# Seven block products in place of eight for gate and up, with the sums put back into PSUM

**Profile.** How to read it: one execution, slowest core, us unless ns; L and a number is a source line. 1 busy time by engine, 2 the same in 40 slices (tenths; PEclk the granted TensorE clock), 3 DMA queues, 4 the chain that set the end, 5 groups by cost and what they waited for, 6 DMA issues and landing times.

```text
span 427.5 us, 6261 instructions
## 1 busy us (share of the span) xinstructions
PE 418.3 (98%) x1862; PEld 345.0 (81%) x1862; DVE 230.9 (54%) x357; ACT 178.8 (42%) x322; POOL 90.9 (21%) x86
## 2 busy tenths in 40 slices
PE   4999999999999999999999999999999999999997
PEld 2888888888888888888888888888888888888885
DVE  3687575566664458645475344435445444454444
ACT  2645434434433355353346344343443344334434
POOL 3206999999950000000001000000000000000000
PEclk8899999999999999999999999999999999999999
DMA  7733243211111121111114121121111111112002
GB/s 175 268 124 148 73 137 134 55 56 37 49 62 37 48 63 37 38 37 37 38 39 136 37 73 37 37 73 38 37 53 58 37 49 61 37 44 67 14 0 98
DMA packets 17227, 28.59 MB, mean 67 GB/s; under 512 B 2096, under 2 KB 8640, under 8 KB 16960
## 3 DMA queue, kind: packets, MB, share of 16 engines
q1 hardware_dynamic: 16384, 26.62, 19.6%
q0 software_dynamic: 416, 1.06, 1.1%
q10 hardware_dynamic: 416, 0.79, 0.5%
HBM read 26.36 MB, written 2.10 MB: 67 GB/s over the span
## 4 chain that ended last, share of the span: by engine, by line
PE 97%; DMA 1%; DVE 1%; issue 0%; ACT 0%; POOLq 0%
PE gate L663 11%; PE gate L665 11%; PE gate L664 11%; PE up L663 11%; PE up L664 11%; PE up L665 11%; PE acc L663 10%; PE acc L665 10%; PE acc L664 10%; DMA logits<-cond 1%; PE acc L706 1%; PE acc L709 1%; PE acc L705 1%; PE up L740 0%; PE gate L740 0%
## 5 line engine op out<-in xcount | busy, mean ns | idle before, releaser
L476 DVE SCALAR_TENSOR_TENSOR hidden<-gelu,pair_weight,up 128x512 f32<-128x512 f32 x96 | 71.7, 747 | 152.0 <-PE up L665 140.4
L338 ACT CAST h_high<-hidden 128x512 fp32r<-128x512 f32 x96 | 59.8, 623 | 121.2 <-DVE hidden L476 121.2
L332 ACT ACTIVATE gelu<-gate 128x512 f32<-128x512 f32 x96 | 57.4, 598 | 101.9 <-PE gate L665 101.8
L483 DVE TENSOR_TENSOR h_low<-hidden,h_high 128x512 fp32r<-128x512 f32 x96 | 75.0, 781 | 22.8 <-ACT h_high L338 21.5
L663 PE MATMUL gate<-x_high,gu_high 128*128 128x512 f32 x192 | 75.4, 393 | 4.7 <-DVE x_low L549 4.7
L665 PE MATMUL gate<-x_high,gu_low 128*128 128x512 f32 x192 | 75.2, 392 | 0.0
L664 PE MATMUL gate<-x_low,gu_high 128*128 128x512 f32 x192 | 75.2, 392 | 0.0
L663 PE MATMUL up<-x_high,gu_high 128*128 128x512 f32 x192 | 75.2, 392 | 0.0
L664 PE MATMUL up<-x_low,gu_high 128*128 128x512 f32 x192 | 75.0, 391 | 0.0
L665 PE MATMUL up<-x_high,gu_low 128*128 128x512 f32 x192 | 75.0, 390 | 0.0
L663 PE MATMUL acc<-h_high,dn_high 128*128 128x512 f32 x192 | 74.8, 390 | 0.0
(11 more groups left out here) (113 smaller groups left out, 323.3 us busy)
## 6 DMA issues: line engine op xcount, KB each, us to landing
gu_raw<-w_gate_up SPq DMA_DIRECT2D x48, 256.0 KB, 2.7
dn_raw<-w_down SPq DMA_DIRECT2D x48, 128.0 KB, 2.0
g<-mix SPq DMA_DIRECT2D x2, 2048.0 KB, 7.9
x<-xT SPq DMA_DIRECT2D x2, 512.0 KB, 10.8
outT<-y POOLq DMA_DIRECT2D x4, 256.0 KB, 3.4
outT<-y SPq DMA_DIRECT2D x4, 256.0 KB, 2.1
x<-xT ACTq DMA_DIRECT2D x1, 512.0 KB, 10.1
m<-mask SPq DMA_DIRECT2D x2, 256.0 KB, 7.2
```

The costliest lines, as they stand in the source:

```text
L332: act.activation(gelu[:, t, :], gate[t][:], ACT.Gelu_apprx_tanh).then_inc(gelu_done, 1)
L338: act.copy(h_high[:, slot, t, :], hidden[:, t, :]).then_inc(hh_done, 1)
L476: dve.scalar_tensor_tensor(hidden[:, t, :], gelu[:, t, :], pair_weight[:, bass.ds(p, 1)], up[t][:], ALU.mult, ALU.mult).then_inc(h_done, 1)
L483: dve.tensor_tensor(h_low[:, slot, t, :], hidden[:, t, :], h_high[:, slot, t, :].bitcast(F32), ALU.subtract).then_inc(hl_done, 1)
```

**Timings so far.**

| | before |
|---|---|
| median of 3 runs | 428.77 us |
| span of the profiled execution | 427.5 us |
| TensorE busy (matmuls) | 418.3 us, 98% (1862) |
| VectorE busy | 230.9 us, 54% |
| ScalarE busy | 178.8 us, 42% |
| GpSimd busy | 90.9 us, 21% |
| TensorE in the chain that ended last | 97% |

**Reference program.**

```
def _gemma_mlp(x, gate_w, up_w, down_w):
    g = jnp.einsum('bsh,hi->bsi', x, gate_w)
    u = jnp.einsum('bsh,hi->bsi', x, up_w)
    return jnp.einsum('bsi,ih->bsh', jax.nn.gelu(g, approximate=True) * u, down_w)
...
x = x + _L0_cond_ref(...)   # shared expert + two weighted experts per batch
x = x + _L1_cond_ref(...)   # x W_base + bias + a low-rank term mixed by cond
x = x + _L2_cond_ref(...)   # x times a masked mixture of 8 matrices + bias
x = x + _L3_cond_ref(...)   # the same again
```

**Change tried.** The two halves of the tokens and the two outputs, gate and up, together are a 2 by 2 block product over the two feature blocks. Chunks 0 and 1 keep the eight products. From chunk 2 on seven products of sums of blocks are made (Strassen's identity in a form with shared sums). The sums of the weight blocks (four 128 by 128 blocks per chunk) are made by GpSimd, the sums of the x blocks once per batch. Four of the products add into a PSUM bank that already holds another product or a sum: ScalarE copies bank x into bank y ahead of the fourth product and copies two banks out to p7 and t0; VectorE adds t0 into banks w and z, and makes c22, the up output of the second half, from z and p7. ScalarE now splits seven weight blocks per chunk where it split four, and GpSimd, not VectorE, makes their low parts.

All loops are unrolled into straight-line programs. The gate and up weights have three buffers (before: two). The mixture of the third layer moves from GpSimd to VectorE, one matrix per chunk, in chunks 3 to 18; that of the second layer stays on GpSimd, in chunks 1 to 16. The sums and splits of the second batch's x stand in chunks 5 and 8 to 14. The fold of the later layers stands in chunks 26 to 37, one step per chunk, and the first batch's final product in chunks 38 to 41.

The core of the new program (`c` is the chunk, `fast(c)` counts chunks from the third on):

```diff
+            def gate_up_sums(c):
+                s = c % WS
+                pool.wait_ge(gu_in[s], 16 * (c // WS + 1))
+                step(pool.tensor_tensor(gu_raw[:, s, E1:E3 + 1, :], gu_raw[:, s, U1:G0 + 1, :],
+                                        gu_raw[:, s, U0:U0 + 1, :].to_broadcast([P, 2, P]), ALU.subtract))
+                step(pool.tensor_tensor(gu_raw[:, s, E2, :], gu_raw[:, s, E1, :], gu_raw[:, s, G0, :], ALU.add))
+                pool.tensor_tensor(gu_raw[:, s, E4, :], gu_raw[:, s, G1, :], gu_raw[:, s, E2, :], ALU.subtract
+                                   ).then_inc(gusum_done, 1)
...
+                pool.tensor_tensor(gu_low[:, s, 1:8, :], gu_raw[:, s, 1:8, :], gu_high[:, s, 1:8, :].bitcast(F32),
+                                   ALU.subtract).then_inc(gul_done, 1)
...
+            x_sums_of(0)
+            gate_up_sums(PLAIN)
+            for c in range(ALL):
+                if PLAIN <= c + 2 < ALL:
+                    gate_up_low(c + 2)
+                if PLAIN < c + 3 < ALL:
+                    gate_up_sums(c + 3)
...
+            def seed_y(c):
+                act.wait_ge(p1_done, fast(c))
+                if c == PLAIN:
+                    act.wait_ge(hid_done[1], PLAIN)
...
+                act.copy(bank_y[:], bank_x[:]).then_inc(seed_done, 1)
+            def take_p7(c):
+                act.wait_ge(p7_done, fast(c))
+                if c > PLAIN:
+                    act.wait_ge(c22_done, fast(c) - 1)
+                act.copy(p7[:], bank_w[:]).then_inc(p7_out, 1)
+            def take_t0(c):
+                act.wait_ge(p6_done, fast(c))
+                if c > PLAIN:
+                    act.wait_ge(z_seeded, fast(c) - 1)
+                    act.wait_ge(w_seeded, fast(c) - 1)
+                act.copy(t0[:], bank_y[:]).then_inc(t0_out, 1)
...
+            for c in range(ALL):
+                if c > 0:
+                    gelu_step(c - 1, 1)
+                if c >= PLAIN:
+                    seed_y(c)
+                if c > 0:
+                    hidden_high(c - 1, 1)
+                if c == 1:
+                    for n in (1, 2, 3):
+                        split_sum(0, n)
+                if c >= PLAIN:
+                    take_p7(c)
+                    take_t0(c)
+                    if c + 2 < ALL:
+                        gate_up_high(c + 2)
+                gelu_step(c, 0)
+                down_high(c)
+                if c == 0:
+                    split_sum(0, 0)
+                hidden_high(c, 0)
+                if c < PLAIN:
+                    gate_up_high(c + 2)
+                n = c - NEXT_X_FROM
+                if 0 <= n < 3:
+                    for t in range(HALVES):
+                        act.wait_ge(x1_in[t], 16)
+                    split_x(1, (R1, R2, R3)[n], xblock(1, (0, 1, 1)[n], (0, 0, 1)[n]))
+                elif 3 <= n < 7:
+                    split_sum(1, n - 3)
+                later_layers(c)
...
+            def recombine(c):
+                dve.wait_ge(t0_out, fast(c))
+                dve.wait_ge(p7_out, fast(c))
+                dve.tensor_tensor(bank_w[:], bank_w[:], t0[:], ALU.add).then_inc(w_seeded, 1)
+                dve.wait_ge(p5_done, fast(c))
+                dve.tensor_tensor(bank_z[:], bank_z[:], t0[:], ALU.add).then_inc(z_seeded, 1)
+                dve.wait_ge(z_seeded, fast(c))
+                dve.tensor_tensor(c22[:], bank_z[:], p7[:], ALU.add).then_inc(c22_done, 1)
...
+            for c in range(ALL):
+                if c > 0:
+                    hidden_step(c - 1, 1)
+                    hidden_low(c - 1, 1)
+                if c == 1:
+                    for n in (1, 2, 3):
+                        split_sum(0, n)
+                if c >= PLAIN:
+                    recombine(c)
+                hidden_step(c, 0)
+                down_low(c)
+                if c == 0:
+                    split_sum(0, 0)
+                if c == CHUNKS:
+                    x1(0, 0)
+                hidden_low(c, 0)
+                if c == CHUNKS:
+                    x1(0, 1)
+                if c == PLAIN + 1:
+                    router_weights()
+                if c == SUMS_AT:
+                    for t in range(HALVES):
+                        dve.wait_ge(x1_in[t], 16)
+                    seventh_sum(1)
+                if MIX3_FROM <= c < MIX3_FROM + BATCHES * GROUPS:
+                    mix_third((c - MIX3_FROM) // BATCHES, (c - MIX3_FROM) % BATCHES)
+                n = c - NEXT_X_FROM
+                if 0 <= n < 3:
+                    split_x(1, (R1, R2, R3)[n], xblock(1, (0, 1, 1)[n], (0, 0, 1)[n]))
+                elif 3 <= n < 7:
+                    split_sum(1, n - 3)
+                later_layers(c)
...
+            for c in range(PLAIN, ALL):
+                gate_up_ready(c)
+                pe.wait_ge(gelu_done[0], c)
+                if c == BIAS_AT + 1:
+                    pe.wait_ge(bias_done, BATCHES)
+                product_of(bank_x, G0, R1, c, True, False).then_inc(p1_done, 1)
+                if c in (PLAIN, CHUNKS):
+                    pe.wait_ge(xbl_done, 8 if c == PLAIN else 15)
+                pe.wait_ge(hid_done[0], c)
+                product_of(bank_w, E3, R7, c, True, False).then_inc(p7_done, 1)
+                pe.wait_ge(gelu_done[1], c)
+                product_of(bank_z, E1, R5, c, True, False).then_inc(p5_done, 1)
+                pe.wait_ge(seed_done, fast(c))
+                product_of(bank_y, E2, R6, c, False, True).then_inc(p6_done, 1)
+                down(c - 1, 0)
+                product_of(bank_x, G1, R2, c, False, True).then_inc(gate_done[0], 1)
+                pe.wait_ge(w_seeded, fast(c))
+                product_of(bank_w, U1, R4, c, False, True).then_inc(up0_done, 1)
+                later_layers(c)
+                down(c - 1, 1, range(KT if c < ALL - 1 else 1))
+                if c == BIAS_AT:
+                    bias_products()
+                pe.wait_ge(c22_done, fast(c))
+                product_of(bank_z, E4, R3, c, False, True).then_inc(gate_done[1], 1)
```

More of the change, by code:

```diff
@@ L54, with fast @@
 CHUNKS = JOBS * CPE
[L55 to L59, removed]
+ALL = BATCHES * CHUNKS
+WARM_UP = 11
+PLAIN = 2
+U0, U1, G0, G1, E1, E3, E2, E4 = range(8)
+R1, R2, R3, R4, R5, R6, R7, X01 = range(8)
+WS = 3
+DS = 2
+GS = 2
+LORA_AT = (27, 28)
+SECOND_THIRD_AT = (30, 31)
+FOLD_AT = (34, 35)
+BIAS_AT = 36
+FINAL_AT = (38, 39, 40, 41)
+LORA_SPLIT_AT = 26
+SECOND_SPLIT_AT = 28
+THIRD_SPLIT_AT = 29
+BIAS_SUM_AT = 32
+X1_SPLIT_AT = (36, 37)
+MIX2_FROM = 1
+MIX3_FROM = 3
+MASK2_AT = MIX2_FROM + BATCHES * GROUPS
+MASK3_AT = MIX3_FROM + BATCHES * GROUPS + 2
+SUMS_AT = 5
+G2_LOAD_AT = range(2 * GS + MIX2_FROM + 3, 2 * GROUPS + MIX2_FROM + 3, 2)
+G3_LOAD_AT = range(2 * GS + MIX3_FROM + 3, 2 * GROUPS + MIX3_FROM + 3, 2)
+NEXT_X_FROM = 8
+def fast(c):
+    return c - PLAIN + 1
 def bass_moe_lora_masked_mixtures(nc, xT, cond, w_gate_up, w_down, w_base, lora_a, lora_b,
@@ L196, in bass_moe_lora_masked_mixtures, with half, xblock @@
         stored = sem("stored")
-        last_stored = sem("last_stored")
+        final_stored = sem("final_stored")
         block = ctx.enter_context(nc.Block())
+        def half(t):
+            return slice(t * TN, (t + 1) * TN)
+        def xblock(b, k, t):
+            return x[:, b, k, half(t)]
         @block.sync
         def _(sp):
[L204 to L221, removed]
@@ L224, in _ @@
                 sp.dma_start(dst[:], src).then_inc(small_in, 16)
[L225 to L234, removed]
+            for q in range(GS):
+                load_g2(q)
+                load_g3(q)
@@ L239, in _ @@
[L239 to L243, removed]
-            for n in range(KT * HALVES):
[L245 to L248, removed]
@@ L249, in _ @@
-            sp.wait_ge(last_stored, 16 * HALVES * KT)
+                        expert.append(sp.value_load(pick_safe[0:1, b, j - 1:j], min_val=0, max_val=EXPERTS - 1))
+                load_gate_up(c, expert[c // CPE])
+                load_down(c - 2, expert[(c - 2) // CPE])
+                if c in G2_LOAD_AT:
+                    load_g2(GS + G2_LOAD_AT.index(c))
+                if c in G3_LOAD_AT:
+                    load_g3(GS + G3_LOAD_AT.index(c))
+                for n, at in enumerate(FINAL_AT):
+                    if c == at + 5:
+                        sp.wait_ge(final_out, n + 1)
+                        sp.dma_start(outT[0, n % KT, :, half(n // KT)], y[:, n, :]).then_inc(stored, 16)
@@ L252, in _ @@
+            for c in range(ALL - 2, ALL):
+                load_down(c, expert[c // CPE])
+            for n in range(KT * HALVES):
+                sp.wait_ge(final_out, KT * HALVES + n + 1)
+                sp.dma_start(outT[1, n % KT, :, half(n // KT)], y[:, n, :]).then_inc(final_stored, 16)
+            sp.wait_ge(stored, 16 * KT * HALVES)
+            sp.wait_ge(final_stored, 16 * KT * HALVES)
         @block.gpsimd
@@ L266, in _, with mask @@
+            def mask(out, by):
```

(245 more changed lines are left out.)

708 lines of the change are left out of this document (375 added, 333 removed).

**After the run.** Slower: a run takes 1.5% more time than it did.

The changed kernel takes 435.57 us (median, 435.5 to 436.25) beside 428.87 us for the kernel before on the same chip: 1.0146 times as long, 95% interval 1.0129 to 1.0163. It is slower by 6.7 us where 20 us less was forecast.

What follows compares the result with a forecast made beforehand. TensorE was taken to bound the kernel: 428.8 us less 31 for the removed products plus 11 of waits (7 in chunks with extra work, 2 at the start, 2 at the end) gives 409 us, 400 to 423 in 8 of 10.

Steps and rivals of the forecast that it cites:

- A product of three passes less in 46 chunks: In 46 of the 48 chunks, one product of three passes removed, 0.68 us each: 31 us off the path setting the end.
- The ring of an ordinary chunk: Path from a chunk's last product to the next chunk's up bank: about 4.4 us, fitting in seven products' 4.75 us.
- About 7 us of waits: In some 20 chunks with mixing, splits of x or later layers, 0.7 to 1.6 us extra work: 7 us of waits.
- 2 us at the start: At the kernel's start, the sums of x come late: 2 us added.
- 2 us at the end: At the end, the last hidden half comes after the last product and nothing fills TensorE: 2 us added.
- The strongest way to lose: Copies and adds on PSUM run long or queue; 0.9 us wait in each of 46 chunks, about 438 us; slower 0.10.

**Why the prediction was wrong.**

The main cause of the 435.6 us, where 409 was forecast: the change keeps GpSimd reading SBUF in every chunk (sums and low parts of the weight blocks, beside the second layer's mixture), and while it does, VectorE's instructions with two SBUF inputs wait their turn. With these three cut to one column on GpSimd, and nothing changed on the other engines, the kernel took 410.2 us; with GpSimd then kept busy by fills that read nothing, 410.4 us. It takes both engines near full: in chunks 42 to 46 GpSimd reads in every chunk too (14.21 of 20 us busy), but VectorE has room (14.49 of 20 us) and nothing is lost.

The account: 428.9 us less 31 for the products is 398; 435.6 is 38 us above that, and 25.4 of the 38 go with GpSimd's reads (2.5 ahead of chunk 3, 18.4 in chunks 3 to 19, 4.4 behind). Of the other 12 or so, 6.9 us remain in chunks 3 to 19 of the run with those reads cut: 4.6 of them in two chunks where GpSimd still worked at full width, on the sums of the second batch's x and on masks, and 1.3 in the chunk with the router weights. The rest, at the start, at the end and in the later layers' chunks, was not taken apart.

- *A product of three passes less in 46 chunks gives 31 us.* Right. Where TensorE is busy throughout, a chunk takes 7.48 us, against 36 matmuls in 160.00 us / 708 x 36 = 8.14 us before.
- *The ring of an ordinary chunk fits: from a chunk's last product through gelu, hidden, its split, two copies and one add to the product into the next chunk's up bank, about 4.4 us where seven products give 4.75.* Right for the chunks without extra work: chunks 42 to 46 take 7.48 us each, with TensorE busy without a gap. Copies out of PSUM took 0.57 to 0.59 us and adds with a PSUM input 0.69 to 0.70, a little less than supposed.
- *About 7 us of waits in some 20 chunks with extra work.* This is the step that failed: the mechanism was named, but its price was far too low, and VectorE's work in such a chunk was not added up. Chunks 3 to 19 alone were over 7.48 us each by 25.4 us (that the gain with GpSimd's reads cut is 25.4 us too is chance; 18.4 us are in both). The forecast took the slowing beside GpSimd as 878 in place of 690 ns, a mean from 60 to 200 us of the kernel before, in which VectorE had slack and GpSimd's 59.2 us of work in that stretch all lay ahead of 140 us. From 60 to 140 us, beside GpSimd's work, the same split took 1005 ns:

```profile
L483 DVE TENSOR_TENSOR h_low<-hidden,h_high 128x512 fp32r<-128x512 f32 x19 | 19.1, 1005 | 2.4 <-ACT h_high L338 2.1
```

In the changed kernel the split of hidden took 1171 ns and hidden of the second half 1164 ns, since its up input had moved from PSUM to SBUF; that form was priced at 0.75 us. VectorE then needs in a chunk that mixes and splits x about 2 x 1.17 + 0.98 + 0.94 + 0.78 + 1.16 + 0.74 + 2.08 = 9.0 us (two splits of hidden, a mixture step, a split of x, the split of down's weights, hidden of either half, three adds), and such chunks took 9.0 us. The records overlap a little and VectorE also waits 0.7 us for ScalarE, so the sum is not exact. At the times measured with GpSimd's work cut to one column, the same list is 2 x 0.69 + 0.75 + 0.68 + 0.42 + 0.75 + 0.74 + 2.08 = 6.8 us, under 7.48, and such chunks took 7.6 us.

- *2 us at the start, where the sums of x come late, and 2 us at the end.* No wait of TensorE for the sums of x shows. At the start it waited 2.6 us for the split of x itself, where the kernel before waited 4.7 us, and in chunk 2 it waited 0.97 us for gelu and 0.78 us for the copy into the seed bank: about the 2 us of the forecast, but not for the reason given. For the late splits of hidden it waited 1.1 us in three steps, two of them (0.33 and 0.43 us) at the end, where it also waited 0.35 us for a split of x: less than forecast.
- *The strongest way to lose: the ring doesn't fit, as copies and adds with PSUM on both sides take longer or queue behind other work.* The side was right and half the reason: the adds did come late, behind VectorE's other work, but no PSUM instruction was longer than priced. (With 0.9 us of wait in each of 46 chunks, 428.8 - 31 + 41.4 gives 439 us, where the prediction had 438.)

Moving the third layer's mixture to VectorE looks like a second cause, and hardly is one: its removal from the changed kernel (one column in place of 512) brought 435.6 to 427.8 us, but with GpSimd's reads cut to one column as well only 410.2 to 408.5 us (one run each; 3.1 us less in chunks 3 to 19 of the traces). It is dear because it is one more turn to wait for: on one column it still took 536 ns, and 214 ns where GpSimd's reads were cut.

Not tried: the changed kernel with all of its work and another place for GpSimd's reads. What the waits of the later layers cost in chunks 20 to 46 was not taken apart.

**What to carry to other kernels.**

Work handed to GpSimd is not free because GpSimd is idle: price it by the VectorE instructions with two SBUF inputs that run beside it, each of which may wait for a GpSimd instruction (here a split took 1171 ns on average in place of 693), and look at whether it stands on the path. Here an operand of VectorE that stayed in PSUM was out of this, and one moved to SBUF entered it: hidden took 739 ns with up in PSUM and 1164 ns with it in SBUF. Take the slowed time from a stretch in which GpSimd works throughout, not from a mean over one in which it also rests. When a stretch has both engines near full, add up VectorE's work per chunk at the slowed times, not at the times alone, and compare the sum with the chunk.

**What the runs showed that was not expected.**

Even a tiny instruction can wait for a whole GpSimd instruction. In the time of chunk 4 VectorE makes the router weights in a serial chain of 2 to 16 elements each; from its timeline and GpSimd's:

```profile
45.72 1.62 DVE L729 TENSOR_SCALAR top_w<-top_w,prob_sum 128x2 f32<-128x2 f32 x2
```

```profile
46.02 1.29 POOL L367 TENSOR_TENSOR a<-a,term 128x512 f32<-128x512 f32 x1
```

The pair takes 1.62 us for two elements each, and ends at 47.34 us, 0.03 us after GpSimd's add (47.31). With GpSimd's sums, low parts and mixture cut to one column the same pair took 0.49 us, the whole chain 2.2 us in place of 3.4, and TensorE's wait in this chunk 1.02 us. In the changed kernel the add into the up bank came so late that TensorE stood still for 2.79 us, and then its clock was lower:

```profile
51.27 0.67 PE L796 MATMUL up<-xb_high,gu_high 128*128 128x512 f32 x1 [2.79 <-DVE up L640]
51.74 0.63 PE L797 MATMUL up<-xb_high,gu_low 128*128 128x512 f32 x1
52.16 0.63 PE L798 MATMUL up<-xb_low,gu_high 128*128 128x512 f32 x1
```

```profile
51.00:55.00 4.00, 3.73 (x9) 2.94 (x10) 3.27 (x7) 1.74 (x4) 3.45 (x3) 0.57 0.01 3
```

The granted clock was 0.57 on average from 51 to 55 us, and matmuls started 0.43 us apart in place of 0.23, the lower of the two levels (1.2 GHz). Nine matmuls at 0.2 us more cost about 1.8 us, so this chunk's 12.15 us are 4.67 us over 7.48: the wait and the clock behind it.
